# Moving part of the mixing's denominator work from VectorE to GpSimd and ScalarE

## The diff under test

The own exponential was capped after it was scaled, twice, inside two VectorE operations (own value and sum). Now GpSimd takes the minimum of k and a per-channel room (30 - u) before the exponential, ScalarE writes the own weight to SBUF, and GpSimd makes the own value. The backward scan of the denominator writes PSUM; VectorE adds the own weight there. The maximum with the floor becomes two steps on ScalarE: relu(den - floor), then + floor.

```diff
# GpSimd
+            def bounded(k):
+                b, m, l = steps[k]
+                n, i = shares[k], k % 2
+                g.wait_ge(s["side_loaded_%d" % (n % 2)], 16 * (n // 2 + 1))
+                if k >= 2:
+                    g.wait_ge(s["factor_squared"], 2 * k - 2)
+                g.tensor_scalar(EU[:, i, :], kbuf[:, n % 2, :], room[:, l, m:m + 1], None, ALU.min).then_inc(s["side_bounded"], 1)
             def seeded(k):
                 i = k % 2
+                g.wait_ge(s["own_exp_scaled"], k + 1)
+                g.wait_ge(s["backward_scanned"], 2 * k + 2)
+                g.tensor_tensor(F[:, i, 1, :], G[:, i, 0, :], vs[:, shares[k] % 2, :], ALU.mult).then_inc(s["own_value_ready"], 1)
                 g.wait_ge(s["own_value_ready"], k + 1)
-                g.wait_ge(s["backward_scanned"], 2 * k + 2)
                 g.tensor_tensor(G[:, i, 1, :], G[:, i, 1, :], F[:, i, 1, :], ALU.add).then_inc(s["numerator_summed"], 1)
...
                 if k < len(steps) and fresh[k]:
                     exponentials(shares[k])
+                bounded(k)
                 seeded(k - 1)
...
# rows: bounded(scan) after seeded(weigh); mix: bounded(scan) before seeded(weigh)
# ScalarE
             def own_exp(k):
                 b, m, l = steps[k]
-                if not fresh[k]:
-                    a.wait_ge(s["side_capped"], shares[k] + 1)
-                if k >= 1:
-                    a.wait_ge(s["denominator_floored"], k)
-                a.activation(own_ps, kbuf[:, shares[k] % 2, :], ACT.Exp, bias=ul[:, l, m:m + 1]).then_inc(s["own_exp_ready"], 1)
+                i = k % 2
+                a.wait_ge(s["side_bounded"], k + 1)
+                if k >= 2:
+                    a.wait_ge(s["denominator_seeded"], k - 1)
+                a.activation(G[:, i, 0, :], EU[:, i, :], ACT.Exp, bias=ul[:, l, m:m + 1]).then_inc(s["own_exp_ready"], 1)
                 a.wait_ge(s["own_exp_ready"], k + 1)
-                a.activation(own_ps, own_ps, ACT.Copy, scale=kappa[:, l, m, b:b + 1]).then_inc(s["own_exp_scaled"], 1)
+                a.activation(G[:, i, 0, :], G[:, i, 0, :], ACT.Copy, scale=kappa[:, l, m, b:b + 1]).then_inc(s["own_exp_scaled"], 1)
             def seed(k):
+                b, m, l = steps[k]
                 i = k % 2
+                a.wait_ge(s["denominator_summed"], k + 1)
+                a.activation(own_ps, own_ps, ACT.Relu, bias=sunk[:, l, m, b:b + 1]).then_inc(s["denominator_sunk"], 1)
+                a.wait_ge(s["denominator_sunk"], k + 1)
+                a.wait_ge(s["own_value_ready"], k + 1)
+                a.activation(G[:, i, 0, :], own_ps, ACT.Identity, bias=floor[:, l, m, b:b + 1]).then_inc(s["denominator_floored"], 1)
                 a.wait_ge(s["denominator_floored"], k + 1)
...
# VectorE
                 for dst in range(2):
-                    nc.vector.tensor_tensor_scan(rev(G[:, i, dst, :]), d.broadcast_to([P, T]), rev(F[:, i, dst, :]),
+                    if dst == 0 and k >= 1:
+                        v.wait_ge(s["denominator_floored"], k)
+                    summed = own_ps if dst == 0 else G[:, i, 1, :]
+                    nc.vector.tensor_tensor_scan(rev(summed), d.broadcast_to([P, T]), rev(F[:, i, dst, :]),
                                                  edge_ps[:, dst:dst + 1], ALU.mult, ALU.add).then_inc(s["backward_scanned"], 1)
-            def own_weight(k):
-                v.wait_ge(s["own_exp_scaled"], k + 1)
-                v.wait_ge(s["backward_scanned"], 2 * k + 2)
-                nc.vector.scalar_tensor_tensor(F[:, i, 1, :], own_ps, cap[:, l, m, b:b + 1], vs[:, shares[k] % 2, :],
-                                               ALU.min, ALU.mult).then_inc(s["own_value_ready"], 1)
             def add_own(k):
-                    nc.vector.scalar_tensor_tensor(own_ps, own_ps, cap[:, l, m, b:b + 1], G[:, i, 0, :],
-                                                   ALU.min, ALU.add).then_inc(s["denominator_summed"], 1)
-            def floor_under(k):
-                    v.wait_ge(s["denominator_summed"], k + 1)
-                    nc.vector.tensor_scalar(G[:, i, 0, :], own_ps, floor[:, l, m, b:b + 1], None, ALU.max).then_inc(s["denominator_floored"], 1)
+                    v.wait_ge(s["own_exp_scaled"], k + 1)
+                    v.wait_ge(s["backward_scanned"], 2 * k + 1)
+                    nc.vector.tensor_tensor(own_ps, own_ps, G[:, k % 2, 0, :], ALU.add).then_inc(s["denominator_summed"], 1)
```

More of the change, by code:

```diff
@@ L21 @@
 SEED = float(0x7EF311C3)
-E30 = float(np.exp(np.float64(30.0)))
 SELECT_AT = 2
@@ L129, in build_program @@
         kappa = sb("kappa", [P, 2, CT, B], f32)
-        cap = sb("cap", [P, 2, CT, B], f32)
         floor = sb("floor", [P, 2, CT, B], f32)
+        sunk = sb("sunk", [P, 2, CT, B], f32)
+        room = sb("room", [P, 2, CT], f32)
         wl = sb("wl", [P, 2, CT], f32)
@@ L195, in build_program @@
                  "identity_ready side_capped exp_ready value_scaled exp_value_ready own_exp_ready "
-                 "own_exp_scaled edge_set forward_scanned backward_scanned own_value_ready "
+                 "own_exp_scaled room_ready side_bounded denominator_sunk edge_set forward_scanned backward_scanned own_value_ready "
                  "denominator_summed denominator_floored numerator_summed seed_ready denominator_seeded "
@@ L309, in load_k @@
                 if n >= 2:
-                    sp.wait_ge(s["own_exp_ready"], last_of[n - 2] + 1)
+                    sp.wait_ge(s["side_bounded"], last_of[n - 2] + 1)
                     sp.wait_ge(s["value_scaled"], n - 1)
@@ L426, in low_product @@
                 g.tensor_tensor(lo, value(i), factor(i, sb_), ALU.mult).then_inc(s["weights_low"], 1)
+            g.wait_ge(s["room_ready"], 1)
+            bounded(0)
             exponentials(0)
@@ L453, in rows @@
                     seeded(weigh)
+                if scan is not None:
+                    bounded(scan)
                 if first:
@@ L931, in scans @@
                 for dst in range(2):
-                    nc.vector.tensor_tensor_scan(rev(G[:, i, dst, :]), d.broadcast_to([P, T]), rev(F[:, i, dst, :]),
+                    if dst == 0 and k >= 1:
+                        v.wait_ge(s["denominator_floored"], k)
+                    summed = own_ps if dst == 0 else G[:, i, 1, :]
+                    nc.vector.tensor_tensor_scan(rev(summed), d.broadcast_to([P, T]), rev(F[:, i, dst, :]),
                                                  edge_ps[:, dst:dst + 1], ALU.mult, ALU.add).then_inc(s["backward_scanned"], 1)
-            def own_weight(k):
-                b, m, l = steps[k]
-                i = k % 2
-                v.wait_ge(s["own_exp_scaled"], k + 1)
-                v.wait_ge(s["backward_scanned"], 2 * k + 2)
-                nc.vector.scalar_tensor_tensor(F[:, i, 1, :], own_ps, cap[:, l, m, b:b + 1], vs[:, shares[k] % 2, :],
-                                               ALU.min, ALU.mult).then_inc(s["own_value_ready"], 1)
             def add_own(k):
                 if k is not None:
-                    b, m, l = steps[k]
-                    i = k % 2
-                    nc.vector.scalar_tensor_tensor(own_ps, own_ps, cap[:, l, m, b:b + 1], G[:, i, 0, :],
-                                                   ALU.min, ALU.add).then_inc(s["denominator_summed"], 1)
-            def floor_under(k):
-                if k is not None:
-                    b, m, l = steps[k]
-                    i = k % 2
-                    v.wait_ge(s["denominator_summed"], k + 1)
-                    nc.vector.tensor_scalar(G[:, i, 0, :], own_ps, floor[:, l, m, b:b + 1], None, ALU.max).then_inc(s["denominator_floored"], 1)
+                    v.wait_ge(s["own_exp_scaled"], k + 1)
+                    v.wait_ge(s["backward_scanned"], 2 * k + 1)
+                    nc.vector.tensor_tensor(own_ps, own_ps, G[:, k % 2, 0, :], ALU.add).then_inc(s["denominator_summed"], 1)
             def first_factor(k):
@@ L992, in weigh_and_divide @@
                 first_factor(r)
-                floor_under(w)
                 second_factor(r)
@@ L999, in slot @@
                     exponentials(shares[k])
-                if k >= 1:
-                    own_weight(k - 1)
                 weigh_and_divide(k - 1 if k >= 1 else None, k - 2 if k >= 2 else None)
@@ L1014, in _ @@
             nc.vector.tensor_scalar(sc[:, :], tf[:, 1, :], 0.05, 0.45, ALU.mult, ALU.add).then_inc(s["mixing_scales_ready"], 1)
+            nc.vector.tensor_scalar(room[:, :, :], ul[:, :, :], -1.0, 30.0, ALU.mult, ALU.add).then_inc(s["room_ready"], 1)
             v.wait_ge(s["decay_scale_ready"], 1)
-            flat = [t[:, :, :, :].rearrange("p l m b -> p (l m b)") for t in (decay, kappa, cap, floor)]
+            flat = [t[:, :, :, :].rearrange("p l m b -> p (l m b)") for t in (decay, kappa, floor, sunk)]
             link(nc.vector.tensor_tensor(decay[:, :, :, :].rearrange("p l m b -> p (l m) b"),
@@ L1024, in _ @@
```

(13 more changed lines are left out.)

## The computation

```python
ek = jnp.exp(jnp.minimum(kf, 30.0))
ekv = ek * vf
# nf, df: forward scans of ekv, ek with decay; nb, db: backward scans
euk = jnp.exp(jnp.minimum(u[None, None, :] + kf, 30.0))
num = nf + nb - ekv + euk * vf
den = df + db - ek + euk
base = jax.nn.sigmoid(r) * (num / jnp.maximum(den, 1e-08))
out = base * (0.8 + 0.2 * tf)
```

## Baseline

| what | before |
|---|---|
| median of 3 runs | 672.08 us (671.43 to 673.56) |
| profiled execution | 670.72 us, span 669.0 us |
| VectorE (DVE) busy | 555.6 us, 83% |
| TensorE (PE) matmul busy | 402.8 us, 60% |
| GpSimd (POOL) busy | 347.8 us, 52% |
| ScalarE (ACT) busy | 311.7 us, 47% |
| mean granted TensorE clock | 0.869 |
| share of DVE, PE, issue, ACT in the chain that ended last | 55%, 21%, 16%, 5% |

### Its profile

How to read it: one execution, slowest core, us unless ns; L and a number is a source line. 1 busy time by engine, 2 the same in 40 slices (tenths; PEclk the granted TensorE clock), 3 DMA queues, 4 the chain that set the end, 5 groups by cost and what they waited for, 6 DMA issues and landing times.

```text
span 669.0 us, 5852 instructions
## 1 busy us (share of the span) xinstructions
PE 402.8 (60%) x1719; PEld 176.0 (26%) x1731; DVE 555.6 (83%) x837; ACT 311.7 (47%) x590; POOL 347.8 (52%) x280
## 2 busy tenths in 40 slices
PE   0000054645868784777788767876987999980100
PEld 0000021212323332333333323332433445430000
DVE  3799999999999987896988869879897694148897
ACT  2556524446545465354536643644466234253081
POOL 2246577676675573553556735544666421254083
PEclk9999997768898977987989968878998999995555
DMA  7500000200005001000000100000000000000024
GB/s 275 209 16 16 32 0 16 79 0 16 17 0 205 16 19 45 16 0 17 16 1 16 64 0 16 8 8 1 0 1 4 1 0 1 1 0 0 1 94 157
DMA packets 11344, 23.22 MB, mean 35 GB/s; under 512 B 1520, under 2 KB 1712, under 8 KB 11056
## 3 DMA queue, kind: packets, MB, share of 16 engines
q1 hardware_dynamic: 11312, 22.85, 9.3%
HBM read 18.65 MB, written 4.19 MB: 34 GB/s over the span
## 4 chain that ended last, share of the span: by engine, by line
DVE 55%; PE 21%; issue 16%; ACT 5%; POOL 1%; DMA 1%; DVEq 0%; SPq 0%; POOLq 0%; ACTq 0%
DVE F L925 11%; DVE G L932 8%; PE ps L764 5%; PE ps L766 5%; PE ps L765 5%; DVE ps L949 3%; DVE F L941 3%; DVE z L892 2%; DVE Tg L1200 2%; DVE xs L1140 2%; DVE ps L977 2%; DVE base_lo L1113 2%; PE ps L853 1%; DVE z L1092 1%; DVE q L977 1%
## 5 line engine op out<-in xcount | busy, mean ns | idle before, releaser
L764 PE MATMUL ps<-base_hi,wg_hi 128*128 128x512 f16 x352 | 148.6, 422 | 124.8 <-DVE Tg L1200 96.8
L765 PE MATMUL ps<-base_lo,wg_hi 128*128 128x512 f16 x352 | 147.6, 419 | 0.0
L766 PE MATMUL ps<-base_hi,wg_lo 128*128 128x512 f16 x352 | 147.6, 419 | 0.0
L481 POOL TENSOR_TENSOR h_lo<-Tg,h_hi 128x512 f16<-128x512 f32 x44 | 51.4, 1169 | 142.4 <-ACT h_hi L715 142.3
L764 PEld LDWEIGHTS ps<-base_hi,wg_hi 128*128 128x128 f16 x352 | 37.2, 106 | 183.1 <-DVE Tg L1200 107.1
L932 DVE TENSOR_TENSOR_SCAN G<-ps,F 128x512 f32<-128x512 f32 x64 | 78.9, 1274 | 1.1
L851 PE MATMUL ps<-wd_hi,h_hi 128*128 128x512 f16 x176 | 67.8, 385 | 13.2 <-DVE z L1092 12.0
L715 ACT ACTIVATE h_hi<-Tg 128x512 f16<-128x512 f32 x44 | 27.6, 628 | 88.1 <-DVE Tg L1204 88.1
L853 PE MATMUL ps<-wd_hi,h_lo 128*128 128x512 f16 x176 | 67.6, 384 | 0.8 <-issue 0.2
L852 PE MATMUL ps<-wd_lo,h_hi 128*128 128x512 bf16 x164 | 62.9, 384 | 0.0
L400 POOL TENSOR_TENSOR EU<-G,F 128x512 f32<-128x512 f32 x32 | 41.9, 1310 | 27.6 <-ACT F L557 27.6
(11 more groups left out here) (170 smaller groups left out, 901.0 us busy)
## 6 DMA issues: line engine op xcount, KB each, us to landing
kbuf<-in_kT SPq DMA_DIRECT2D x20, 256.0 KB, 3.0
xTb<-in_xT SPq DMA_DIRECT2D x4, 1024.0 KB, 5.9
z<-in_x SPq DMA_DIRECT2D x4, 1024.0 KB, 9.4
out<-z SPq DMA_DIRECT2D x16, 256.0 KB, 2.1
z<-in_gu_pack SPq DMA_DIRECT2D x1, 1408.0 KB, 7.9
z<-in_dn_pack SPq DMA_DIRECT2D x1, 1280.0 KB, 14.4
xf<-in_gu_scale SPq DMA_DIRECT2D x1, 704.0 KB, 9.2
h_hi<-in_dn_scale SPq DMA_DIRECT2D x1, 640.0 KB, 15.4
```

What stands on the lines that cost most here:

```text
L481: g.tensor_tensor(h_lo[:, j, :], Tg[:, j % 2, :], h_hi[:, j, :], ALU.subtract).then_inc(s["hidden_low"], 1)
L764: nc.tensor.matmul(dst, wg_hi[:, m, cols], base_hi[:, m, :], start=(m == 0), stop=False)
L765: nc.tensor.matmul(dst, wg_hi[:, m, cols], base_lo[:, m, :], start=False, stop=False)
L766: return nc.tensor.matmul(dst, wg_lo[:, m, cols], base_hi[:, m, :], start=False, stop=(m == CT - 1))
```

## On the chip

Change in run time: +6.3%.

The changed kernel takes 714.71 us (median of 4 runs, 713.99 to 716.55) against 672.42 us before: ratio 1.0632, 95% interval 1.0604 to 1.0661, so 42 us slower. The forecast was 668 us with a range of 656 to 682 us.

A forecast was written before the change was run, and what follows sets the result against it. VectorE was taken to bound the stages where the change acts. Start-up -8 us, batch 0 about +3, batches 1 and 2 near +1, last batch and tail unchanged: sum -4, giving 668 us, range 656 to 682.

The forecast's parts named there:

- VectorE bounds these stages, so 1.3 us less a step is worth up to 42 us: Start-up and unpacking: VectorE nearly full; two operations fewer in each of 32 steps, 42 us if nothing else bound.
- The saving turns into a wait, and the scan starts 0.7 us later: Step near 345 us: denominator's backward scan waits for minimum, exponential, scaling and two floor steps, starting about 0.7 us later.
- A step is priced by itself, with 4 us of loss at most in batches 0 to 2: Mixing steps: the 9 of batch 0 lose about 3 us together, the 16 of batches 1 and 2 near +1.
- The start-up steps keep 1.3 us each, -8 us: Six start-up steps: code and weight products give 3 us of cover, so each keeps 1.3 us, -8 us.
- It ends slower if the chain feeds itself in neighbouring steps, 680 us: GpSimd, ScalarE, GpSimd chain across neighbouring steps: another 1 us in some 12 steps, 680 us; chance of slower 0.38.

## Looking back

### Why the prediction was wrong

The main cause: the minimum on GpSimd was put in front of the own exponential, and the floor of the preceding step behind that exponential in ScalarE's order. This closed a ring over ScalarE and GpSimd from one step to the next. In one slot of the unpacking stage it was 14.23 us long, and the denominator's backward scans of neighbouring steps came 14.22 us apart where 12.86 us lay between them before, with VectorE as the full engine; over seven such intervals it was 116.7 against 105.5 us. With the same operations, but the floor ahead of the exponential and the own value ahead of the minimum, the kernel took 680.8 us instead of 714.7 us. That is 34 of the 42 us.

- *VectorE bounds these stages, so 1.3 us less a step is worth up to 42 us.* The removal was real (busy time 555.6 to 519.5 us) and worth something only where nothing else took over. With the minimum and its cap left out, all other moves kept, the kernel took 662.1 us: 9 us of gain out of the 42.
- *The saving turns into a wait, and the scan starts 0.7 us later.* Right in kind: the scan waited 56.9 us for the floor. In a step of batch 1 the scan came 1.2 us later after ekv (the product of exponential and value) than before, in part because the minimum took 1.56 us and not 1.0 to 1.3 us.
- *A step is priced by itself, with 4 us of loss at most in batches 0 to 2.* This is the step that failed. The chain was followed from ekv to the scan and not back round to the next ekv. Floor, seed, two products, squares, the two halves of the hidden value, low weight product, ekv, minimum, exponential, scaling and floor stand end to end in the trace. By the starts of the denominator's backward scans, the 9 steps of batch 0 lost 13.5 us where 3 were forecast, and the 16 of batches 1 and 2 lost 21.6 us where 1 was forecast. With the two backward scans swapped, which took 27 us off VectorE's wait for the floor (56.9 to 30.2), the time stayed at 713.0 us, and the same two floors stayed 14.22 us apart.
- *The start-up steps keep 1.3 us each, -8 us.* Wrong in sign: the scan of the last of them came 7.4 us later, the first matmul 9.9 us later. The cover that was counted on, VectorE's operations on codes and weights, stretched itself. In the changed kernel the seed, and so GpSimd's low product (its half of a weight tile's unpacking), came later and met the four code-bit operations of the next step, which took 3.63 us together instead of 0.62 us. Before:

```profile
46.92 2.12 POOL L426 TENSOR_TENSOR wg_lo<-z,xf 128x1024 bf16<-128x1024 f16 x1
...
49.24 0.62 DVE L892 TENSOR_SCALAR z<-h_lo 128x256 uint16<-128x256 uint16 x4
```

  After:

```profile
52.34 2.30 POOL L438 TENSOR_TENSOR wg_lo<-z,xf 128x1024 bf16<-128x1024 f16 x1
52.58 3.63 DVE L916 TENSOR_SCALAR z<-h_lo 128x256 uint16<-128x256 uint16 x4
...
54.60 1.25 POOL L391 TENSOR_TENSOR ekv<-E,vs 128x512 f32<-128x512 f32 x1
56.14 0.41 DVE L925 TENSOR_SCALAR z<-z 128x1024 uint16<-128x1024 uint16 x1
```

  After, VectorE's four short operations end 0.4 us after GpSimd falls idle (55.85 us). By the Trainium skill, "SBUF — State Buffer", section "Who interferes with whom", VectorE in a two-port form, which its tensor_scalar can take, contends with GpSimd for one shared pair of ports: whoever issues first has it for the whole instruction, and the other is blocked. These rows agree with that. The held codes then delay ScalarE's sign step, squares, minimum and floor. With the floor ahead of the exponential and the own value ahead of the minimum, and nothing else changed, the first matmul came at 89.8 us and a code-bit operation had a mean of 418 ns again, so this too hung on the order.
- *It ends slower if the chain feeds itself in neighbouring steps, 680 us.* This was the mechanism that came true, named but under-priced: 1 us in 12 steps, where the steps of the unpacking stage alone came 1.6 us further apart than before (116.7 against 105.5 us for seven), and the start-up was left out of it.
- GpSimd's load by itself was not the cause. With a minimum and a product of the same shapes added on GpSimd to the kernel before, 83 us of work that no other engine's compute waits for, it took 673.9 us, ratio 1.0033.

The last 9 us, which the order did not give back, come from where the feed-forward work is in its row groups. By the starts of the denominator's backward scans, in the two stretches that hold them the kernel with the better order lost 8.3 and 7.3 us against the kernel before, about as much as the changed kernel (9.4 and 7.7 us); in the stretches between them it gained on the kernel before. In the row groups the floor stood ahead of the exponential and the own value ahead of the minimum from the start, so there was no order to mend. The forecast had no term of their own for them. With the minimum left out these stretches still lost 5.1 and 4.4 us against the kernel before. What makes up the loss there stays open. It is not the place of ScalarE's tanh: moved ahead of the floor steps, it left the changed kernel at 721.5 us and the better-ordered one at 682.3 us, and VectorE's wait for the tanh (21.9 us, then 5.6 us) came back in large part as a wait for the squares (0.6 us, then 12.6 us) in the changed kernel. Which of the two moves of the order gave back how much of the 34 us was not run either.

### What to carry to other kernels

Before an operation goes from the full engine to an emptier one, follow its result round to the same place of the next step, through every in-order queue on the way, and compare the length of that ring with the period that the full engine sets. Here GpSimd took 83 us of added work for 2 us of time while nobody waited for it; nearly the same load cost 42 us once each step waited for part of it. When an engine's wait is found, test whether it closes the loop: here nearly half of VectorE's new wait could be filled with other work, and the time stayed the same.

### What the runs showed of the hardware

- A minimum with a per-partition operand on GpSimd, 128x512 f32, took 1549 to 1571 ns (mean 1560), more than a product of two such tensors (1267 ns), though it reads one tensor less; on VectorE the minimum of such a tensor with a constant took 420 ns at the median in the kernel before.
- Short VectorE operations of 211 ns (128x256, 16 bit) took up to 2357 ns where GpSimd was at work, in the changed kernel; 2141 ns in the kernel before.
- VectorE's 128x1024 f16 product took 0.69 us at 56.58 us and at 169.96 us in the changed kernel and 1.66 us in a start-up step of the kernel before (at 50.89 us, beside GpSimd's ekv and sum).
- In the changed kernel the 128x512 backward scan that writes PSUM took 1296 ns in the mean, the one that writes SBUF 1262 ns, 34 ns less.
